# First token tile projected in plain fp32, second weight half one step on, modulation weighed behind the maximum, last item's sums on VectorE

## The chip, the cores and the metric

The kernel runs on the 8 cores of one Trainium2 chip, two dies of four cores. Each core does its own part with no exchange between cores. The metric is the device time of the slowest core, in microseconds (us).

## What is computed

Two transformer blocks, on x of shape (2, 2048, 512) and a conditioning vector per batch entry.

```
# block 0, on all tokens
ada = silu(cond) @ W_ada + b_ada            # six modulation vectors
x = rmsnorm(x) * scale1 * (1 + sc_msa) + sh_msa
q, k, v = split(x @ W_qkv + b_qkv)          # windows of 128 tokens, 8 heads of 64
o = softmax(rope(q) rope(k)^T / 8) v
x = res + g_msa * (o @ W_out + b_out)
x = x + g_mlp * ffn(modulated rmsnorm(x))   # 512 -> 2048 -> 512, gelu
# block 1
h = gamma * layernorm(x) + beta             # gamma, beta from cond
q, k, v = split(h @ Wqkv^T + bqkv)          # 16 heads of 32, over all 2048 tokens
o = softmax(q k^T) / sqrt(512) v
h1 = o @ Wp^T + bp + x
out = gamma * layernorm(h1) + beta + h1
```

A core owns one batch entry's keys and values (it does block 0 on all 2048 tokens) and, in block 1, the queries and outputs of its own 512 tokens.

## The kernel before, in words

Five phases follow one another in every engine's queue: `window_attention` (0 to about 315 us), `feed_forward`, `project_qkv`, `full_attention` (about 809 to 1012 us) and `output`. All engines run orders written out by hand; semaphores tie them.

A projection is three products (`triple`, L72 to L74): an operand is split into `hi`, its value rounded to the fast fp32r form, and `lo`, the rest, and hi*lo, lo*hi and hi*hi are summed. ScalarE rounds a weight part (`round_hi`, L139, 128x2048), VectorE takes the rest (`rest_lo`, L144); `split_rows` (L557, L559) does the same for the token tile. A product of plain fp32 operands shows as two MATMUL records per 128x512 instruction.

**Window attention.** 16 windows (w = 0 to 15) pass a pipeline of steps. In step s TensorE turns the rotated q and k of window s-2 (L697), projects q of window s-1, makes the scores of s-2 (`score`, L711, after it waits on `ol_done`), projects k and v of s-1, turns the probabilities of s-2 (L724, each half waits on `pr_done`), turns the token tile of window s (L685), makes the output projection of s-3, then p times v of s-2 (L745), then a modulation job if there is one (`job`, L666, L669). VectorE, in step s: the rest of the output (`ol`, L567), q bias (L576), maximum (L585, after the scores), k bias (L589), the normalised tile (L466), the softmax division in two halves (L597, L599), rotation (L605 to L609), v bias (L613), the rotated sum (L615), `split_rows`, gate and residual (L620, L625), `finish_job` and at the end `weigh`: four instructions (L549, L550) that weigh a part of W_ada, Wg or Wb by the conditioning vector. `WEIGH_AT` puts the six weighings in steps 1 to 6, `JOB_AT` the eight jobs in steps 2 to 9.

**The start.** The sync queue (SP) loads two token tiles, the two urgent W_ada parts (shift and scale of the first norm), the three 1 MB parts of W_qkv with the biases and tables between them, then the rest. ScalarE's queue loads token tiles 2 and 3. VectorE weighs the urgent parts, TensorE sums them (L651), VectorE makes the columns (the last instruction is L496) and ScalarE then modulates tile 0 (`affine`, L394). Ahead of that `affine`, ScalarE rounds weight part 0; its rest is split between GpSimd and VectorE (`first_rest`, L266).

**Full attention.** Four items of four heads, 16 key tiles (kt) each, over a ring of four probability buffers `prob`. For each kt: four scores (L1677), four exps on ScalarE (L1611), four p-times-v products (`values`, L1698). The softmax sums of a key tile are made in one of three ways: TensorE multiplies `prob` by a constant (`add_sums`, L1682, 8 records), or GpSimd (L1590) or VectorE (`add_up`, L1648) adds `prob` into an accumulator, which TensorE then reduces with one `add_sums`. `PE_SUMS`, `DVE_SUMS` and `POOL_SUMS` say which tile goes where. In the last item TensorE had (6, 9, 12, 14, 15), VectorE (2, 3) and GpSimd the other nine; TensorE reduced VectorE's accumulator at kt 10 and GpSimd's at kt 15. Beside the last item TensorE makes the first twelve pieces of the output projection, one in each kt from 4 on (`PIECE_AT`): nine triples, then three plain fp32 products with the identity (L1885).

Of the kernel before, what the change touches and what calls it, by code (L numbers as in the profile page):

```python
# [18 lines left out]
F32 = mybir.dt.float32  # L19
# [136 lines left out]
def window_attention(nc, whole, common, dram, x1, mods, ones_d, cols, ff_first, ff_rows, T):  # L156
# [6 lines left out]
    with ExitStack() as stack:  # L163
# [35 lines left out]
        xo = m.sb("xo", [P, 2, D])  # L199
        psum = common.psum  # L200
# [30 lines left out]
        weighed, job_mm, made, half_lo = s("weighed"), s("job_mm"), s("made"), s("half_lo")  # L231
# [7 lines left out]
        WEIGH_AT = {1 + i: i for i in range(len(PARTS))}  # L239
# [21 lines left out]

        def first_rest(eng, chunks, sem):

            eng.wait_ge(weights.hi_done, 1)
            c = wqkv[0]
            eng.tensor_tensor(c.lo[:, chunks], c.raw[:, chunks], c.hi[:, chunks].bitcast(F32), ALU.subtract).then_inc(sem, 1)  # L266
# [5 lines left out]
        def sync(sp, beside):  # L272
# [33 lines left out]
            weights.load(sp, 2)  # L306
            sp.dma_start(staged[0][:], part_source(G0)).then_inc(part_loaded[0], 16)
# [31 lines left out]
        def gpsimd(pool):  # L339
# [24 lines left out]
            first_rest(pool, slice(0, C // 2), half_lo)  # L364
# [3 lines left out]
        def scalar(act, beside):  # L368
# [14 lines left out]
            def affine(t, w0):  # L383
                wait(act, xt_mm, t + 1)

                wait(act, hl_done, t)
                if w0 == 0:
                    weights.round_hi(act, 0)
                    act.wait_ge(urgent_done, 3)
                if w0 == N:  # L390
                    act.wait_ge(made, MADE[2])
                scale, shift = (SCALE0, SHIFT0) if w0 < N else (SCALE1, SHIFT1)
                for c in range(C):
                    a = act.activation(hf[:, c], ps_x[:, c * P:(c + 1) * P], ACT.Identity,  # L394
                                       scale=column(cols, scale, c), bias=column(cols, shift, c))
# [43 lines left out]
            for t in range(FIRST):  # L439
                act.wait_ge(xn_done, t + 1)  # L440
                act.dma_start(xw[:, t], dram["x"][(t + FIRST) * P:(t + FIRST + 1) * P, :]).then_inc(x_loaded[t], 16)
# [11 lines left out]
        def vector(dve, beside):  # L453
# [43 lines left out]

            first_rest(dve, slice(C // 2, C), weights.lo_done)
# [54 lines left out]
            def split_rows(t, w0):  # L553
# [4 lines left out]
                wait(dve, hh_done, t + 1)  # L558
                dve.tensor_tensor(to_l, hf[:], to_h.bitcast(F32), ALU.subtract).then_inc(hl_done, 1)  # L559

            def step(s_):
# [9 lines left out]
                if live(w1, N):  # L571
# [5 lines left out]
                    if w1 == 0:  # L577
                        weights.rest_lo(dve, 2)
# [1470 lines left out]
```

## Time and profile before

| | us |
|---|---|
| median of three runs | 1045.92 |
| the three runs | 1033.63, 1151.23, 1045.92 |
| the profiled execution | 1031.82 |
| its span on the slowest core (core 1) | 1030.0 |
| spans of the eight cores | 1023.7 to 1030.0 |
| TensorE busy | 981.3 (95%) |
| VectorE busy | 617.1 (60%) |
| ScalarE busy | 423.3 (41%) |
| GpSimd busy | 325.9 (32%) |

A row of the timeline has the start, the duration, the engine, the line, the operation and the tiles; in brackets the idle time before it and what ended that. Two instructions of an engine may overlap by 0.1 us, since one starts while the other drains. TensorE's records overlap more, so its pace is read from starts. The view of the chain tells what the end of the run waited for, in order of time.

### The profile page before, as it was taken

To read this page: it belongs to the slowest core of one execution; us is meant where nothing else is said; L and a number is where in the kernel's file an instruction comes from. 1 tells how busy PE (TensorE), PEld (TensorE's weight loads), DVE (VectorE), ACT (ScalarE), POOL (GpSimd) and SP (SyncE) were. 2 spreads that over 40 slices of the span, in tenths; PEclk is the share of its full clock that TensorE was granted. 3 is DMA by queue.
4 is the path that set the end of the run, shared out by engine and by line. 5 is a ranking of instruction groups with operands and counts; after the bars stand their busy time and mean duration, and the time that the engine had idled before them with its cause. 6 is when DMAs were issued, how large, how long until landed. Compare 5 with 4: busy or idle time off the path is not lost.

```text
span 1030.0 us, 13392 instructions; the slowest of 8 cores (1023.7 to 1030.0 us)
## 1 busy us (share of the span) xinstructions
PE 981.3 (95%) x5045; PEld 717.7 (70%) x5045; DVE 617.1 (60%) x935; ACT 423.3 (41%) x1003; POOL 325.9 (32%) x217
## 2 busy tenths in 40 slices
PE   2899999999999999999999999999999999999997
PEld 2677787777877887888788788887788644444343
DVE  3787878688764554242424336447889867566604
ACT  2444444555653431221212122244432566666663
POOL 1111110112111132020202202032320499998892
PEclk9999999999999999999999999999999999999998
DMA  8704010412215501100110141187687307010101
GB/s 256 250 23 143 31 63 31 147 46 71 60 62 146 202 11 52 52 21 1 52 62 10 52 133 41 37 143 190 145 167 171 78 1 151 4 41 2 52 1 41
DMA packets 44106, 83.44 MB, mean 81 GB/s; under 512 B 4330, under 2 KB 4798, under 8 KB 43843
## 3 DMA queue, kind: packets, MB, share of 16 engines
q1 hardware_dynamic: 41636, 77.96, 27.7%
q10 hardware_dynamic: 2406, 4.63, 2.1%
q8 instruction: 40, 0.66, 0.3%
q14 instruction: 24, 0.20, 0.1%
HBM read 58.84 MB, written 15.80 MB: 72 GB/s over the span
## 4 chain that ended last, share of the span: by engine, by line
PE 80%; DVE 10%; DMA 4%; ACT 2%; issue 2%; SPq 1%; POOL 0%; DVEq 0%; ACTq 0%
PE psum L72 18%; PE psum L74 18%; PE psum L73 18%; PE psum L1677 6%; PE psum L1117 6%; PE psum L1698 5%; PE psum L1682 2%; DMA win_wqkv_raw<-in_w_qkv 2%; DMA all_kst<-qkv_fl 2%; PE psum L711 2%; PE psum L745 1%; PE psum L697 1%; PE psum L724 1%; ACT win_pr L424 1%; DVE all_mx L1136 1%
## 5 line engine op out<-in xcount | busy, mean ns | idle before, releaser
L1136 DVE TENSOR_REDUCE all_mx<-psum 128x1 f32<-128x512 f32 x256 | 161.6, 683 | 50.8 <-PE psum L1117 50.0
L1590 POOL TENSOR_TENSOR l_acc<-l_acc,l_prob 128x2048 f32<-128x2048 f32 x34 | 158.5, 4660 | 13.5 <-ACT l_prob L1611 9.6
L1611 ACT ACTIVATE l_prob<-psum 128x512 f32<-128x512 f32 x256 | 130.9, 614 | 64.1 <-PE psum L1677 63.7
L912 ACT ACTIVATE ff_g<-psum,l_cols 128x512 f32<-128x512 f32 x64 | 44.0, 689 | 246.7 <-PE psum L74 246.7
L948 DVE CAST ff_gh<-ff_g 128x512 fp32r<-128x512 f32 x64 | 34.8, 544 | 173.3 <-ACT ff_g L912 170.8
L72 PE MATMUL psum<-l_rows_hi,l_w_lo 128*128 128x512 f32 x208 | 82.7, 397 | 1.3 <-DVE l_w_lo L144 1.3
L72 PE MATMUL psum<-win_wqkv_hi,win_hl 128*128 128x512 f32 x192 | 80.9, 421 | 2.7 <-DVE win_hl L559 1.9
L73 PE MATMUL psum<-l_rows_lo,l_w_hi 128*128 128x512 f32 x208 | 81.3, 391 | 0.0
L74 PE MATMUL psum<-l_rows_hi,l_w_hi 128*128 128x512 f32 x208 | 81.3, 391 | 0.0
L73 PE MATMUL psum<-win_wqkv_lo,win_hh 128*128 128x512 f32 x192 | 77.5, 404 | 0.0
L74 PE MATMUL psum<-win_wqkv_hi,win_hh 128*128 128x512 f32 x192 | 77.2, 402 | 0.0
L1117 PE MATMUL psum<-all_kst,all_qst 96*128 96x512 f32 x192 | 74.6, 407 | 1.8 <-DVE all_mx L1136 0.9
L72 PE MATMUL psum<-ff_w_hi,ff_gl 128*128 128x512 f32 x192 | 75.7, 394 | 0.0
L74 PE MATMUL psum<-ff_w_hi,ff_gh 128*128 128x512 f32 x192 | 74.9, 390 | 0.0
L73 PE MATMUL psum<-ff_w_lo,ff_gh 128*128 128x512 f32 x192 | 74.7, 389 | 0.0
L348 POOL TENSOR_TENSOR win_var<-win_ss,all_eps 128x1 f32<-128x1 f32 x20 | 5.8, 288 | 215.6 <-ACT win_sq L381 215.6
L1677 PE MATMUL psum<-all_qst,all_kst 98*128 98x512 f32 x192 | 73.1, 427 | 0.8 <-ACT l_prob L1611 0.8
L424 ACT ACTIVATE win_pr<-psum,win_negmax 128x128 f32<-128x128 f32 x128 | 45.0, 378 | 57.5 <-DVE win_negmax L585 57.5
L1698 PE MATMUL psum<-l_prob,l_v 128*32 128x512 f32 x512 | 62.7, 595 | 0.0
L1677 PEld LDWEIGHTS psum<-all_qst,all_kst 98*128 98x128 f32 x192 | 34.7, 188 | 35.5 <-ACT l_prob L1611 26.5
L904 POOL TENSOR_TENSOR ff_xo<-ff_xo,ff_xres 128x512 f32<-128x512 f32 x16 | 20.7, 1322 | 100.2 <-DVE ff_xo L999 100.2
L893 POOL TENSOR_TENSOR ff_var<-ff_ss,all_eps 128x1 f32<-128x1 f32 x12 | 5.5, 462 | 143.5 <-ACT ff_xn L933 143.5
(227 smaller groups left out, 2127.4 us busy)
## 6 DMA issues: line engine op xcount, KB each, us to landing
ff_w_raw<-in_w_ff SPq DMA_DIRECT2D x5, 1024.0 KB, 17.2
win_xres<-in_x SPq DMA_DIRECT2D x16, 256.0 KB, 2.9
x<-win_xo SPq DMA_DIRECT2D x16, 256.0 KB, 2.0
ff_xw<-x SPq DMA_DIRECT2D x16, 256.0 KB, 2.6
ff_xres<-x SPq DMA_DIRECT2D x16, 256.0 KB, 4.6
x<-ff_xo SPq DMA_DIRECT2D x16, 256.0 KB, 2.0
qkv_xw<-x SPq DMA_DIRECT2D x16, 256.0 KB, 6.0
all_kst<-qkv_fh SPq DMA_DIRECT2D x16, 256.0 KB, 7.6
```

The costliest lines, as they stand in the source:

```text
L72: pe.matmul(out, lhs[1], rhs[0], start=start, stop=False)
L73: pe.matmul(out, lhs[0], rhs[1], start=False, stop=False)
L74: return pe.matmul(out, lhs[0], rhs[0], start=False, stop=stop)
L424: e = act.activation(pr[:, h], score(h), ACT.Exp, bias=negmax[:, 4 * (h % 2) + h // 2:4 * (h % 2) + h // 2 + 1], accum_out=sums[:, h:h + 1])
L912: act.activation(g[:, c_ % 2], ps_f[c_ % 2], ACT.Gelu_apprx_tanh, bias=cols[:, COL["b_ff1"] + c_:COL["b_ff1"] + c_ + 1]).then_inc(gelu_don ...
L948: dve.tensor_copy(gh[:, p], g[:, p]).then_inc(gh_done, 1)
L1117: pe.matmul(self.bank(at), qst[0:96, h, t * P:(t + 1) * P], kst[0:96, h, block * D:(block + 1) * D], start=True, stop=True).then_inc(self. ...
L1136: dve.tensor_reduce(self.mx[:, p, col:col + 1], self.bank(at), AX.X, ALU.max).then_inc(self.done, 1)
L1590: pool.tensor_tensor(a, first, prob[:, kt % RING], ALU.add).then_inc(pool_done, 1)
L1611: act.activation(prob[:, kt % RING, h], ps_st[:, count(item, U, HG * kt + h) % BANKS, :], ACT.Exp).then_inc(exp_done, 1)
L1677: pe.matmul(ps_st[:, n % BANKS, :], kst[item % 3][:, h, kt * P:(kt + 1) * P], qst[item % 3][:, h, :], start=True, stop=True).then_inc(scor ...
L1698: mm = pe.matmul(ps_o[HD * h:HD * h + HD, :], v[kt // 8][:, item, kt % 8, HD * h:HD * h + HD], prob[:, kt % RING, h, :], start=kt == 0, st ...
```

## The change

Four edits.

1. **Tile 0.** The q, k and v products of window 0 are made by `project_first`: four plain fp32 products each, from a tile `hf_first` (the memory of `xo`) and the raw weights, with no split of tile 0 or of the weights ahead. `first_rest` goes, on GpSimd and VectorE; so does the rounding ahead of the first `affine`. Tile 1 is turned after the first product. VectorE's rests move into step 1 (part 0 and tile 1 behind the q bias, parts 1 and 2 at the end of the step), those of the output weight from step 1 to step 2.
2. **Loads.** Weight part 1 is loaded ahead of the bias. Token tiles 2 and 3 are loaded by SP behind weight part 2 (each behind a wait on `xn_done`), no more by ScalarE's queue.
3. **Weighing.** `weigh` stands behind the maximum, not at the end of the step, and runs in steps 2 to 7.
4. **Last item.** VectorE adds key tiles 0 to 13 (13 adds), GpSimd none, TensorE sums tiles 14 and 15 and reduces VectorE's accumulator once, behind the last score.

```diff
-        WEIGH_AT = {1 + i: i for i in range(len(PARTS))}
+        WEIGH_AT = {2 + i: i for i in range(len(PARTS))}
...
             weights.load(sp, 0)
+            weights.load(sp, 1)
             sp.dma_start(bqkv[:].rearrange("p a b -> p (a b)"), ...).then_inc(const_loaded, 16)
-            weights.load(sp, 1)
             sp.dma_start(cos[:], dram["cos"]).then_inc(const_loaded, 16)
             sp.dma_start(sin[:], dram["sin"]).then_inc(const_loaded, 16)
             weights.load(sp, 2)
+            for t in range(FIRST):
+                sp.wait_ge(xn_done, t + 1)
+                sp.dma_start(xw[:, t], ...).then_inc(x_loaded[t], 16)
...
-            first_rest(pool, slice(0, C // 2), half_lo)
...
-                wait(act, hl_done, t)
+                wait(act, hl_done, t - 1)
                 if w0 == 0:
-                    weights.round_hi(act, 0)
                     act.wait_ge(urgent_done, 3)
...
+                to = hf_first if w0 == 0 else hf
...
             for t in range(FIRST):
-                act.wait_ge(xn_done, t + 1)
-                act.dma_start(xw[:, t], ...).then_inc(x_loaded[t], 16)
-            for t in range(FIRST):
                 affine(t, t)
-                weights.round_hi(act, t + 1)
+                weights.round_hi(act, t)
+            weights.round_hi(act, 2)
             for s_ in range(STEPS):
                 step(s_)
-                if s_ == 1:
+                if s_ == 2:
                     weights.round_hi(act, 3)
...
-            first_rest(dve, slice(C // 2, C), weights.lo_done)
...
                     dve.tensor_tensor(qk[:, 0:D], ps_mm[:, 0, :], bqkv[:, 0, :], ALU.add).then_inc(qkv_out, 1)
                     if w1 == 0:
-                        weights.rest_lo(dve, 2)
+                        weights.rest_lo(dve, 0)
+                        split_rows(1, 1)
...
                                       negate=True).then_inc(max_done, 1)
+                if s_ in WEIGH_AT:
+                    weigh(WEIGH_AT[s_])
...
                     dve.tensor_tensor(qkr[:], qkr[:], rot[:], ALU.add).then_inc(rope_done, 1)
+                    if w1 == 0:
+                        weights.rest_lo(dve, 1)
+                        weights.rest_lo(dve, 2)
...
-                if s_ in WEIGH_AT:
-                    weigh(WEIGH_AT[s_])
-
-            for t in range(FIRST):
-                split_rows(t, t)
-                if t == 0:
-                    weights.rest_lo(dve, 1)
+                if s_ == 2:
+                    weights.rest_lo(dve, 3)
...
+            def project_first(n):
+
+                pe.wait_ge(weights.loaded[n], 16)
+                pe.wait_ge(affine_done, 1)
+                for c in range(C):
+                    mm = pe.matmul(ps_mm[:, n % 2, :], hf_first[:, c, :], wqkv[n].raw[:, c, :], start=c == 0, stop=c == C - 1)
+                mm.then_inc(qkv_mm, 1)
...
+                if w1 == 0:
+                    project_first(0)
+                    turn(1)
+                elif live(w1, N):
...
+                if w1 == 0:
+                    project_first(1)
+                    pe.wait_ge(qkv_out, 1)
+                    project_first(2)
+                elif live(w1, N):
...
-    PE_SUMS = [(4, 6, 9, 12, 15)] * END + [(6, 9, 12, 14, 15)]
-    DVE_SUMS = [()] * END + [(2, 3)]
+    PE_SUMS = [(4, 6, 9, 12, 15)] * END + [(KT - 2, KT - 1)]
+    DVE_SUMS = [()] * END + [tuple(range(KT - 2))]
...
-                if item == END and kt == POOL_END:
-                    wait(pe, pool_done, POOL_AT[ITEMS])
-                    add_sums(acc[:, END % 2], False, False)
-                if item == END and kt == DVE_END:
-                    wait(pe, dve_done, DVE_OPS)
-                    add_sums(acc[:, (END + 1) % 2], False, False)
...
+            wait(pe, dve_done, DVE_OPS)
+            add_sums(acc[:, END % 2], False, False)
             wait(pe, exp_done, count(END, U, U))
             add_sums(prob[:, (KT - 1) % RING], False, True).then_inc(sum_mm, 1)
             values(END, KT - 1)
```

The counts that other waits use follow (`hl_done` is one lower everywhere, since tile 0 is no longer split).

## Rows read from the trace of the kernel before

**Rows 1.** The profile's page: busy line, and GB/s in 40 equal slices.
```profile
PE 981.3 (95%) x5045; PEld 717.7 (70%) x5045; DVE 617.1 (60%) x935; ACT 423.3 (41%) x1003; POOL 325.9 (32%) x217
...
GB/s 256 250 23 143 31 63 31 147 46 71 60 62 146 202 11 52 52 21 1 52 62 10 52 133 41 37 143 190 145 167 171 78 1 151 4 41 2 52 1 41
```

**Rows 2.** Timeline of 0 to 60 us: the start up to the first triple.
```profile
21.18 1.91 ACT L139 ACTIVATE win_wqkv_hi<-win_wqkv_raw 128x2048 fp32r<-128x2048 f32 x1 [14.13 <-DMA win_wqkv_raw<-in_w_qkv]
21.19 0.16 DVE L496 SCALAR_TENSOR_TENSOR l_cols<-l_cols 128x4 f32<-128x4 f32 x1
...
23.00 1.49 ACT L394 ACTIVATE win_hf<-psum,l_cols 128x128 f32<-128x128 f32 x4
...
27.62 0.79 PE L72 MATMUL psum<-win_wqkv_hi,win_hl 128*128 128x512 f32 x1 [1.90 <-DVE win_hl L559]
...
28.55 1.91 ACT L139 ACTIVATE win_wqkv_hi<-win_wqkv_raw 128x2048 fp32r<-128x2048 f32 x1 [4.06 <-DMA win_wqkv_raw<-in_w_qkv]
```

**Rows 3.** The chain of 0 to 60 us: start, duration, what the end waited for.
```profile
28.84 0.43 PE psum L74
...
32.62 0.24 PE psum L74
...
41.71 1.10 PE psum L697 x8
...
47.15 1.09 PE psum L711 x16
```

**Rows 4.** DMA issues of 0 to 60 us: size of one, median us to landing.
```profile
win_xw<-in_x ACTq DMA_DIRECT2D x2, 256.0 KB, 9.6
```

**Rows 5.** A stretch of 3.38 us; the column after POOL is the granted clock.
```profile
42.82:46.20 3.38, 3.38 (x9) 2.62 (x9) 3.31 (x4) 1.28 (x4) 1.94 (x2) 0.52 0.99 306
```

**Rows 6.** Timeline of VectorE in step 3 (65 to 99 us).
```profile
65.29 1.22 DVE L585 TENSOR_REDUCE win_negmax<-psum 128x8 f32<-128x1024 f32 x1 [0.75 <-PE psum L711]
68.28 0.69 DVE L589 TENSOR_TENSOR win_qk<-psum,win_bqkv 128x512 f32<-128x512 f32 x1 [1.77 <-PE psum L74]
...
77.56 0.49 DVE L549 TENSOR_SCALAR l_w_raw_hi<-l_w_raw_hi,win_silu 128x512 f32<-128x512 f32 x1
...
80.33 0.68 DVE L567 TENSOR_TENSOR win_ol<-psum,win_oh 128x512 fp32r<-128x512 f32 x1
...
82.36 1.23 DVE L585 TENSOR_REDUCE win_negmax<-psum 128x8 f32<-128x1024 f32 x1 [0.75 <-PE psum L711]
```

**Rows 7.** The chain of 110 to 190 us: steps 8 and 9.
```profile
150.98 1.09 PE psum L711 x16
...
157.89 0.87 PE psum L724 x8
...
167.76 1.09 PE psum L711 x16
```

**Rows 8.** Stretches of the last item, columns as in rows 5.
```profile
976.75:979.56 2.81, 2.81 (x16) 1.39 (x15) 0.00 (x0) 2.04 (x5) 2.67 (x2) 1.00 0.00 0
...
988.86:993.40 4.54, 4.54 (x32) 1.92 (x31) 0.00 (x0) 2.08 (x5) 4.02 (x1) 1.00 0.00 0
```

**Rows 9.** The chain of 940 to 1030 us.
```profile
998.49 0.86 PE psum L1885 x2
...
1011.22 1.11 PE psum L1682 x8
```

**Rows 10.** Timeline of TensorE: the sums of key tile 14.
```profile
1006.36 1.06 PE L1682 MATMUL psum<-l_prob,all_scale 128*32 128x512 f32 x8
```

**Rows 11.** Timeline of VectorE before and in the last item.
```profile
953.97 6.56 DVE L144 TENSOR_TENSOR l_wp_lo<-l_wp_raw,l_wp_hi 128x2048 fp32r<-128x2048 f32 x1
966.18 3.38 DVE L1621 RECIPROCAL psum<-psum 128x256 f32<-128x256 f32 x2 [5.66 <-PE psum L1682]
...
971.23 2.29 DVE L1648 TENSOR_TENSOR l_acc<-l_prob 128x2048 f32<-128x2048 f32 x1 [0.94 <-ACT l_prob L1611]
```

**Rows 12.** Timeline of GpSimd: its last four adds of the third item.
```profile
943.56 21.39 POOL L1590 TENSOR_TENSOR l_acc<-l_acc,l_prob 128x2048 f32<-128x2048 f32 x4 [1.94 <-ACT l_prob L1611]
```

More of the change, by code:

```diff
@@ L199, in window_attention @@
         xo = m.sb("xo", [P, 2, D])
+        hf_first = xo[:, 0].rearrange("p (c t) -> p c t", c=C)
         psum = common.psum
@@ L230, in window_attention @@
         part_loaded = [s(f"part_loaded{n}") for n in range(6)]
-        weighed, job_mm, made, half_lo = s("weighed"), s("job_mm"), s("made"), s("half_lo")
+        weighed, job_mm, made = s("weighed"), s("job_mm"), s("made")
         STEPS = N + 4
@@ L260, in window_attention @@
         AT0 = {w: t for t, w in enumerate(ORDER)}
[L262 to L266, printed above, removed]
         def score(h):
@@ L306, in sync @@
             weights.load(sp, 2)
+            for t in range(FIRST):
+                sp.wait_ge(xn_done, t + 1)
+                sp.dma_start(xw[:, t], dram["x"][(t + FIRST) * P:(t + FIRST + 1) * P, :]).then_inc(x_loaded[t], 16)
             sp.dma_start(staged[0][:], part_source(G0)).then_inc(part_loaded[0], 16)
@@ L557, in split_rows @@
                 dve.tensor_copy(to_h, hf[:]).then_inc(hh_done, 1)
-                wait(dve, hh_done, t + 1)
+                wait(dve, hh_done, t)
                 dve.tensor_tensor(to_l, hf[:], to_h.bitcast(F32), ALU.subtract).then_inc(hl_done, 1)
@@ L627, in step @@
                     finish_job(JOB_AT[s_])
-                if s_ in WEIGH_AT:
-                    weigh(WEIGH_AT[s_])
-            for t in range(FIRST):
-                split_rows(t, t)
-                if t == 0:
-                    weights.rest_lo(dve, 1)
+                if s_ == 2:
+                    weights.rest_lo(dve, 3)
             for s_ in range(STEPS):
                 step(s_)
-                if s_ == 1:
-                    weights.rest_lo(dve, 3)
         def tensor(pe, beside):
@@ L672, in project @@
             def project(w, p, n):
-                if w == 0:
+                if w == 1:
                     weights.wait_split(pe, n)
-                    pe.wait_ge(half_lo, 1)
                 for c in range(C):
@@ L698, in step @@
                         mm.then_inc(qkt_mm, 1)
-                if live(w1, N):
-                    wait(pe, hl_done, AT0[w1] + 1)
+                if w1 == 0:
+                    project_first(0)
+                    turn(1)
+                elif live(w1, N):
+                    wait(pe, hl_done, AT0[w1])
                     wait(pe, qkv_out, 3 * w1)
@@ L754, in tensor @@
             urgent_parts()
-            turn(1)
             for s_ in range(STEPS):
@@ L760, in tensor @@
                     beside(pe, 2)
-        more = dict(qkv_mm=(qkv_mm, 3 * N), gated=(gated_done, N), prt_out=(prt_out, 2 * N), rows=(hl_done, N + K),
+        more = dict(qkv_mm=(qkv_mm, 3 * N), gated=(gated_done, N), prt_out=(prt_out, 2 * N), rows=(hl_done, N + K - 1),
                     affine=(affine_done, N + K), x1=(x1_done, N), weights=next_weights, sems=m.sems)
@@ L1527, in full_attention @@
     assert LOOK_AT[-1] == len(looks.slots)
-    PE_SUMS = [(4, 6, 9, 12, 15)] * END + [(6, 9, 12, 14, 15)]
-    DVE_SUMS = [()] * END + [(2, 3)]
+    PE_SUMS = [(4, 6, 9, 12, 15)] * END + [(KT - 2, KT - 1)]
+    DVE_SUMS = [()] * END + [tuple(range(KT - 2))]
     POOL_SUMS = [[k for k in range(KT) if k not in PE_SUMS[i] + DVE_SUMS[i]] for i in range(ITEMS)]
-    POOL_AT = [sum(len(k) - 1 for k in POOL_SUMS[:i]) for i in range(ITEMS + 1)]
-    POOL_END, DVE_END = KT - 1, 10
+    POOL_AT = [sum(max(len(k) - 1, 0) for k in POOL_SUMS[:i]) for i in range(ITEMS + 1)]
     DVE_OPS = len(DVE_SUMS[END]) - 1
@@ L1641, in add_up @@
                 if kt == mine[1]:
-                    wait(dve, sum_mm, END)
+                    wait(dve, sum_mm, END - 1)
                     first = prob[:, mine[0] % RING]
@@ L1646, in add_up @@
                     wait(dve, dve_done, dve_after(kt) - 1)
-                    first = acc[:, (END + 1) % 2]
-                dve.tensor_tensor(acc[:, (END + 1) % 2], first, prob[:, kt % RING], ALU.add).then_inc(dve_done, 1)
+                    first = acc[:, END % 2]
+                dve.tensor_tensor(acc[:, END % 2], first, prob[:, kt % RING], ALU.add).then_inc(dve_done, 1)
             dve.wait_ge(*before.more["cleared"])
```

4 lines of the change are left out of this document (1 added, 3 removed).

## The prediction

> **What bounds the kernel now.** I read first the busy line of the page: TensorE is busy for 95% of the span, no other engine for more than 60% [rows 1]. So only TensorE's own work, or a wait of TensorE, can move the end, and the three places of the change must each be read for that. Next I read the timeline and the chain of the first 50 us, the one stretch where TensorE is mostly idle: the first triple starts at 27.62 [rows 2] and window 0's q and k are turned at 41.71 [rows 3]. Then the steps of the window phase, by the starts of the scores (L711), and beside them VectorE's timeline, which shows who waits for whom. Last, the last item of the full attention by stretches: every stretch there is TensorE busy to the hundredth, with ScalarE at 2.04 of 2.81 us [rows 8], so a product taken out of it shortens it.
>
> The profiled execution took 1031.82 us, the lowest of the three runs 1033.63 and their median 1045.92. The three spread by 11%, so the sum below stands against the profiled execution.
>
> **Part 1, tile 0 and the loads.** *When it starts.* Before, ScalarE rounded weight part 0 (21.18, 1.91 us), then modulated tile 0 (23.00 to 24.49), then VectorE split the tile, and the triple began at 27.62. The columns were ready at 21.19 + 0.16 = 21.35 [rows 2]. Now the modulation (1.49) follows the columns at once, and the raw weights are there (they released the rounding at 21.18): the first plain product can start at 21.35 + 0.05 + 1.49 = 22.9. Token tiles 2 and 3 leave ScalarE's queue, where each took 9.6 us to land while the urgent parts were coming in [rows 4]. They are 0.5 MB, at 256 GB/s [rows 1] 2.0 us of the load path, so the columns can come 0 to 2.0 us earlier. I take 0.4, near the lower end, since most of these bytes move after the urgent ones: start 22.5. DMA: Bandwidth & Descriptors of the Trainium skill (Queues, rings and completion order) says that each DMA engine takes turns between the queues it has work for, packet by packet. By that the two tiles took an equal turn with the urgent parts while both were queued, and the gain would lie nearer to 2.0 than to 0.4, the end 1.5 us earlier. The landing time of 9.6 agrees as far as it goes.
>
> *What it costs.* Plain fp32 at full clock takes 0.86 us for a 128x128 by 128x512 product (two records) [rows 9]; a triple takes 3 x 0.24. So the twelve products are dearer on TensorE at full clock: 12 x 0.86 = 10.3 against 36 x 0.24 = 8.6. The pace at the start is not full: triples came every 0.43 us from 27.62 and every 0.24 from about 32.3 [rows 2, 3]. 0.43 is the pace of the 1.2 GHz level: it shows again in a stretch where the granted clock is 0.52 [rows 3, 5]. At that level a plain product takes 2 x 0.86 = 1.72. I let the slow stretch last as before, 4.6 us: 22.5 to 27.1 makes 2.7 products, the other 1.3 take 1.1 us, and q is ready at 28.3. Turning tile 1 takes 0.5, k four products 3.45 (to 32.3), v 3.45 (to 35.8). All at the low level would be 12 x 1.72 = 20.6, all at the high one 10.3: 33.3 to 44.2.
>
> *What must be there.* Part 1 landed at 28.55 [rows 2] and now has the bias and the two token tiles no longer ahead of it, and is wanted at 28.8. Part 2 follows before 32.3. VectorE: q bias at 28.4, rest of part 0 (2.29, the price of a 128x2048 add [rows 11]) to 31.2, split of tile 1 to 32.3, k bias to 33.0, rotation 2.3 to 35.3; it is not late for v at 35.9. v bias and the rotated sum end 2.1 us after v, as they did before (39.6 to 41.7), so window 0 is turned at 38.0 and not at 41.71: **-3.7 us**. Behind it the rests of parts 1 and 2 (2 x 2.2) end at 42.4, while the q product of window 1 ends, and the scores start, at 47.15 - 3.7 = 43.45 [rows 3]. So they are covered with 1 us to spare; without that cover up to 1 us of them would show. The rounding of the output weight and GpSimd's half leave the path and give nothing themselves.
>
> **Part 2, the weighing.** It takes 80.33 - 77.56 = 2.77 us of VectorE. Between the end of the maximum and the k bias VectorE idles 1.77 us in each step [rows 6]. Placed there it delays the k bias and what follows by 2.77 + 0.1 - (68.28 - 66.43) = about 1.0, say 0.9 since instructions overlap by 0.1. The halves of the softmax division end 6.0 and 6.85 us after the start of the scores; TensorE wants them at 6.91 (157.89 - 150.98 [rows 7]) and 7.35. With 0.9 more the first is on time and the second late by 0.4 to 0.5. TensorE has nothing else queued ahead of it, so a step with a weighing costs 16.78 (a step of TensorE's own length, 150.98 to 167.76 [rows 7]) + 0.45 = 17.23. Before, VectorE closed such steps: the weighing stood ahead of L567, which the scores wait for, and a step took 17.07 (65.29 to 82.36 [rows 6]). VectorE's own cycle falls to 17.07 - 2.77 + 0.9 = 15.2, so it does not bind, except in step 2, which gets the rest of the output weight at its end: 47.15 to 64.1 was 16.95, less 2.77, plus 0.9, plus 2.29 = 17.4. From the scores of step 2 to those of step 8 it was 150.98 - 47.15 = 103.83; now 17.4 + 5 x 17.23 = 103.5: **-0.3 us**. The bounds: without the late half -2.6; with the delay in full (0.9 a step) +2.
>
> **Part 3, the last item.** TensorE's sums of tiles 6, 9 and 12 and its reduction at kt 10 go. A kt without one takes 2.81, the stretch with two 4.54, so one is (4.54 - 2.81)/2 = 0.86 [rows 8], four are 3.4. ScalarE needs 2.04 a kt and does not take over. At kt 15 the sums of tile 14 start at 1006.36 [rows 10] and those of tile 15 at 1011.22 [rows 9]: 4.86 us, in which stood the sums, a wait for GpSimd (0.27), the reduction of its accumulator (0.9), p times v, two scores and two exps. Now the first, the last three, and nothing else: 0.9 + 0.95 + 0.5 + 1.15 = 3.5; VectorE's accumulator is reduced while ScalarE makes the last two exps. That is 1.35 more: **-4.8 us**.
>
> The price is on VectorE: 13 adds of 128x2048. The only one in the trace took 2.29 [rows 11], alone. The nearest dear row is L144 at 953.97, the same size, 6.56 us beside GpSimd's adds [rows 11], which took 21.39/4 = 5.35 each there [rows 12]. GpSimd has no add left in this item, and its last one of item 2 ends at 943.56 + 21.39 = 964.95 [rows 12], just before the exps of key tile 1 are done (965.1, where its first add of this item began), so I take 2.2 (2.29 less the overlap). VectorE has besides 3.38 of reciprocals [rows 11] and three small instructions, 5.5 in all. It ends the adds of the first tiles late (tile 4 at about 979.3, its exps done at 974.0), catches up at 0.6 a kt by kt 8, and then adds tile 13 some 2.2 behind its exps, before kt 15. ScalarE waits for the add of tile kt-4: tile 4 is wanted free at about 983.5. Nothing shows. GPSIMD Engine Reference of the Trainium skill (Specifications) says that GpSimd shares its SBUF interfaces with VectorE and collides with VectorE instructions that read two SBUF operands. The pair 6.56 and 2.29 agrees; by that rule too the adds run at 2.29 once GpSimd is silent, and any of them that ran beside it would cost up to 4 us more, spread over both.
>
> **Sum.** 1031.8 - 3.7 - 0.3 - 4.8 = 1023.0. The rest (feed-forward, projections, the first three items, the tail) is untouched and goes by TensorE's own work, so an earlier start arrives at the end whole.
>
> **The rivals.**
> - *The plain products stay at 1.2 GHz.* For: the pace of 0.43 was seen for 4.6 us and again after the pause at 40 us [rows 3, 5]. Against: other plain products ran at full pace. Then v ends at 44, window 0 is turned at 46.2, +4.5 for part 1: 1031.8 + 4.5 - 0.3 - 4.8 = 1031.2, no change. 0.10.
> - *Part 1 gives little*: VectorE, with 4.4 us of rests behind the rotated sum and 2.3 at the end of step 2, or a load moved behind others, takes over, and step 2's scores start where they did; only part 3 counts: 1027. For: the margin is 1 us. 0.15.
> - *More than counted*: full clock from the second product, columns 2 us earlier, the late half hidden: -6.5 - 2.6 - 4.8 gives 1018. 0.10.
> - *Slower: the adds on VectorE become the bound.* The chain is 965.1 + 13a + 5.5; TensorE wants its end at about 1005.5. At a = 2.2 it is there early (it follows the exps); it decides from a = 2.7 on, and eats the rest of the gain from a = 3.4. At the 5.35 of GpSimd's adds [rows 12] it ends at 1040.2, 34.7 late: 1057.7, slower by 2.5%. Against: the row of 2.29. 0.03.
>
> **How the numbers follow.** The forecast (1023, by itself 1020 to 1026) has 0.62, the rivals 0.10, 0.15, 0.10 and 0.03. For 8 in 10 the range must take in 1018 and 1031; since the few runs before had none below 1033.63, 1.8 over the profiled one, and a median well above, I let it reach from 1017 to 1035. A measurement of this kernel can tell about 2% from no change. The forecast is 0.9% and all cases but the last lie within 2%, that one is the 0.03 for slower. The spread of the runs leaves 0.05 for faster, taken from the forecast and the third rival, and 0.92 stays within.
>
> **What would show it.** Part 1: first plain product at 22.5, v ready at 35.8, L697 of window 0 at 38.0, scores of step 2 at 43.5. Part 2: six steps of 17.2 to 17.4 with TensorE waiting 0.4 before the second half of L724, and none before L711. Part 3: 2.81 us a kt from kt 5 to 11, adds of 2.2 to 2.3 us, 3.5 us from the sums of tile 14 to those of tile 15. Wrong it would be by slow products past 27, by VectorE at work when TensorE waits in step 2, or by adds above 2.7 us.

## The result and the profile after

The changed kernel takes 1023.91 us (median of 20 runs), the kernel before 1031.05 (20 runs, the three of the table among them). The ratio is 0.9918, 95% interval 0.9899 to 0.9937: 0.8% or about 8.5 us faster (the medians of all runs lie 7.1 apart). The interval leaves out 1, and the change is under the 2% from which a kernel is called faster here. The ratio leaves out the slow runs, in which the cores of one die ran at a lower clock; they reach 1155 us for the kernel before and 1099 us for the changed one.

The profiled execution has a span of 1021.1 us on its slowest core against 1030.0, so 8.9 less. The busy line of the page after: TensorE is busy for as long as before (981.3) though 44 of its records are gone, VectorE 24.8 us more (617.1) and GpSimd 42 us less (325.9) [rows 1].

```profile
span 1021.1 us, 13313 instructions; the slowest of 8 cores (1017.5 to 1021.1 us)
PE 981.2 (96%) x5001; PEld 713.0 (70%) x5001; DVE 641.9 (63%) x945; ACT 424.0 (42%) x1003; POOL 283.9 (28%) x208
```

The start, from the timeline of 0 to 52 us (the rows that answer to rows 2): the columns are ready at 20.63, the plain products start at 22.38, not at 27.62.

```profile
20.47 0.16 DVE L491 SCALAR_TENSOR_TENSOR l_cols<-l_cols 128x4 f32<-128x4 f32 x1
20.73 1.51 ACT L391 ACTIVATE win_xo<-psum,l_cols 128x128 f32<-128x128 f32 x4 [11.98 <-DVE l_cols L491]
...
22.38 6.57 PE L678 MATMUL psum<-win_wqkv_raw,win_xo 128*128 128x512 f32 x8 [2.21 <-ACT win_xo L391]
...
29.23 7.03 PE L678 MATMUL psum<-win_wqkv_raw,win_xo 128*128 128x512 f32 x16
...
36.29 0.69 DVE L609 TENSOR_TENSOR win_v<-psum,win_bqkv 128x512 f32<-128x512 f32 x1 [0.28 <-PE psum L678]
```

What to see: the first four products (eight records) take 6.57 us, the next eight 7.03. The same work runs at 1.64 us a product and then at 0.86. The granted clock in the records reads 1.00 over both, so that the first ran at the 1.2 GHz level is read from its pace. The chain of the same kernel has the marks of rows 3 and 7, 3.5 us earlier at the turn of window 0 and at the scores of step 2, but only 3.0 us earlier at those of step 8 (150.98 before).

```profile
38.17 1.74 PE psum L697 x8
...
43.66 1.11 PE psum L714 x16
...
147.99 1.09 PE psum L714 x16
```

The turn of window 0 takes 1.74 us here and 1.09 on five of the eight cores. On cores 0, 5 and 6 the pace fell a second time, behind the wait of 1.92 us ahead of it (as in rows 5 on core 1 of the kernel before), and they reach the scores of step 2 some 23.1 us after the columns, the other five 20.6 to 21.2. The slowest cores of the two profiles both have it, so the -3.5 compares like with like.

One cost of the old start stands in no row shown so far. The split of tile 0 began at 24.52 with an instruction of 2.31 us, which takes 0.42 us for every later tile. It ran beside GpSimd's half of the rest of part 0, and the first triple waits for what stands behind it. It is the same on all eight cores. GpSimd's row first, then VectorE's, both of the kernel before:

```profile
23.17 3.38 POOL L266 TENSOR_TENSOR win_wqkv_lo<-win_wqkv_raw,win_wqkv_hi 128x1024 fp32r<-128x1024 f32 x1 [15.17 <-ACT win_wqkv_hi L139]
```

```profile
24.52 2.31 DVE L557 CAST win_hh<-win_hf 128x512 fp32r<-128x512 f32 x1 [0.17 <-ACT win_hf L394]
```

So of the 5.2 us by which TensorE's first product of window 0 comes earlier, 1.9 are what this collision had added to the split. The change takes it away together with the split.

A weighing in its new place (VectorE's timeline, step 4, answers to rows 6): it starts as the maximum ends, and the k bias no longer waits for TensorE.

```profile
79.53 1.22 DVE L579 TENSOR_REDUCE win_negmax<-psum 128x8 f32<-128x1024 f32 x1 [0.41 <-PE psum L714]
80.67 0.48 DVE L542 TENSOR_SCALAR l_w_raw_hi<-l_w_raw_hi,win_silu 128x512 f32<-128x512 f32 x1
81.18 2.33 DVE L543 SCALAR_TENSOR_TENSOR l_w_raw_hi<-l_w_raw_hi,win_silu 128x512 f32<-128x512 f32 x3
83.42 0.68 DVE L585 TENSOR_TENSOR win_qk<-psum,win_bqkv 128x512 f32<-128x512 f32 x1
```

The last item: a stretch of one key tile (columns as in rows 5), with VectorE busy for 2.79 of 2.82 us where it had 0.00, then VectorE's adds and TensorE's end of the item (rows 8 to 11).

```profile
970.25:973.07 2.82, 2.82 (x17) 1.40 (x15) 2.79 (x3) 2.07 (x5) 0.00 (x0) 1.00 0.00 0
```

```profile
961.28 2.29 DVE L1653 TENSOR_TENSOR l_acc<-l_prob 128x2048 f32<-128x2048 f32 x1 [4.56 <-ACT l_prob L1616]
...
973.38 19.05 DVE L1653 TENSOR_TENSOR l_acc<-l_acc,l_prob 128x2048 f32<-128x2048 f32 x8
992.81 2.29 DVE L1653 TENSOR_TENSOR l_acc<-l_acc,l_prob 128x2048 f32<-128x2048 f32 x1 [0.37 <-ACT l_prob L1616]
995.80 2.29 DVE L1653 TENSOR_TENSOR l_acc<-l_acc,l_prob 128x2048 f32<-128x2048 f32 x1 [0.70 <-ACT l_prob L1616]
1003.89 0.96 DVE L1837 RECIPROCAL out_rec<-psum 128x128 f32<-128x128 f32 x1 [5.79 <-PE psum L1687]
```

```profile
999.13 1.06 PE L1687 MATMUL psum<-l_prob,all_scale 128*32 128x512 f32 x8
...
1001.65 1.06 PE L1687 MATMUL psum<-l_acc,all_scale 128*32 128x512 f32 x8
1002.66 1.07 PE L1687 MATMUL psum<-l_prob,all_scale 128*32 128x512 f32 x8
```

An add takes 2.20 us in a row (973.38 to 992.4 for eight and a gap) and the last ends at 998.1, 3.6 us before TensorE wants it. From the sums of tile 14 to those of tile 15 it is 1002.66 - 999.13 = 3.5 us; it was 4.9 [rows 9, 10].

Read from mark to mark, on the slowest core of each profile and as the mean of the eight cores:

| stretch | before | after | difference | mean of the cores |
|---|---|---|---|---|
| 0 to the scores of step 2 | 47.15 | 43.66 | -3.5 | -4.1 (45.08, 41.00) |
| six steps, to the scores of step 8 | 103.83 | 104.33 | +0.5 | +0.2 (104.25, 104.46) |
| to the first score of the last item | 806.09 | 805.28 | -0.8 | |
| to the first reciprocal of the output | 55.38 | 50.62 | -4.8 | -5.3 (55.96, 50.63) |
| to the end | 17.55 | 17.21 | -0.3 | |

The -5.3 of the mean is not all the change's. Before, three of the eight cores take 56.9 us for the item and five 55.37; at its start the granted clock of the three was 0.72 to 0.73 over 6 us, and that of core 1, one of the five, 1.00. In the changed kernel's profile no core has that, in most other profiles with the same last item (below) one or two of eight do. The -4.8 compares two cores without it.

The -0.8 of the third line is one transfer, which both kernels wait for between two phases. It is the same code; the first row is of before, the second of after.

```profile
318.70 5.21 DMA ff_xw<-x
```

```profile
315.76 4.41 DMA ff_xw<-x
```

### The profile page after: what moved, and what is told of

Its sections match the earlier page's. It is cut to its first block, busy times and chain, and to the rows that moved or that the text cites. A ratio compares the mean times of both kernels' runs of the same rounds, so it can differ in the third digit from the quotient of the medians.

```text
span 1021.1 us, 13313 instructions; the slowest of 8 cores (1017.5 to 1021.1 us)
## 1 busy us (share of the span) xinstructions
PE 981.2 (96%) x5001; PEld 713.0 (70%) x5001; DVE 641.9 (63%) x945; ACT 424.0 (42%) x1003; POOL 283.9 (28%) x208
## 3 DMA queue, kind: packets, MB, share of 16 engines
q1 hardware_dynamic: 41924, 78.48, 28.3%
## 4 chain that ended last, share of the span: by engine, by line
PE 83%; DVE 8%; DMA 4%; issue 2%; ACT 2%; SPq 1%; DVEq 0%; ACTq 0%
PE psum L72 18%; PE psum L74 18%; PE psum L73 17%; PE psum L1682 7%; PE psum L1123 6%; PE psum L1703 6%; PE psum L1687 2%; DMA all_kst<-qkv_fl 2%; PE psum L714 2%; PE psum L752 2%; PE psum L697 1%; PE psum L678 1%; DMA l_rows_raw<-in_w_ada 1%; PE psum L731 1%; DVE win_pr L595 1%
## 5 line engine op out<-in xcount | busy, mean ns | idle before, releaser
L1595 POOL TENSOR_TENSOR l_acc<-l_acc,l_prob 128x2048 f32<-128x2048 f32 x27 | 126.4, 4681 | 7.6 <-ACT l_prob L1616 4.1
L72 PE MATMUL psum<-win_wqkv_hi,win_hl 128*128 128x512 f32 x180 | 74.7, 415 | 0.0
L73 PE MATMUL psum<-win_wqkv_lo,win_hh 128*128 128x512 f32 x180 | 71.7, 398 | 0.0
L74 PE MATMUL psum<-win_wqkv_hi,win_hh 128*128 128x512 f32 x180 | 71.6, 398 | 0.0
L72 PE MATMUL psum<-l_rows_hi,ff_w_lo 128*128 128x512 f32 x128 | 50.0, 391 | 0.0
L74 PE MATMUL psum<-l_rows_hi,ff_w_hi 128*128 128x512 f32 x128 | 49.9, 390 | 0.0
```

The costliest lines, as they stand in the source:

```text
L72: pe.matmul(out, lhs[1], rhs[0], start=start, stop=False)
L73: pe.matmul(out, lhs[0], rhs[1], start=False, stop=False)
L74: return pe.matmul(out, lhs[0], rhs[0], start=False, stop=stop)
L1595: pool.tensor_tensor(a, first, prob[:, kt % RING], ALU.add).then_inc(pool_done, 1)
```

## The experiments

All are edits of the changed kernel, except where the text says that the kernel before was edited. Starts, step lengths and the last item are means over the eight cores of the profiled execution; starts and lengths are read from TensorE's timeline (step 2 of the changed kernel is 17.35 there and 17.28 in the chain).

| kernel | ratio to before, interval | scores of step 2 | six steps | steps 2, 3, 4 | last item |
|---|---|---|---|---|---|
| before | 1 | 45.08 | 104.25 | 17.01, 17.46, 17.28 | 55.96 |
| changed | 0.9918 (0.9899 to 0.9937) | 41.00 | 104.46 | 17.35, 17.38, 17.50 | 50.63 |
| weighing back | 0.996 (0.9919 to 1.0001) | 40.48 | 110.77 | 22.05, 18.95, 17.28 | |
| before + weighing | 0.9955 (0.9914 to 0.9996) | 44.34 | 103.41 | 16.00, 17.39, 17.78 | |
| sums back | 0.9927 (0.9893 to 0.9961) | 41.00 | 104.71 | 17.35, 17.38, 17.68 | 55.57 |
| start and loads back | 0.9952 (0.9937 to 0.9968) | 44.21 | 103.20 | 16.00, 17.39, 17.55 | |
| loads back | 0.9933 (0.9911 to 0.9954) | 39.90 | 104.62 | 17.34, 17.39, 17.65 | |
| weighing cut | 0.9882 (0.9813 to 0.9951) | 41.45 | 103.00 | 18.00, 18.05, 16.72 | |
| cut, but for part 1 | 0.9887 (0.9873 to 0.9900) | 40.15 | 101.30 | 16.97, 17.38, 16.73 | 51.05 |
| the same, products without use | 0.9884 (0.9866 to 0.9902) | 39.74 | | | |

### Part 3 undone

```diff
-    PE_SUMS = [(4, 6, 9, 12, 15)] * END + [(KT - 2, KT - 1)]
-    DVE_SUMS = [()] * END + [tuple(range(KT - 2))]
+    PE_SUMS = [(4, 6, 9, 12, 15)] * END + [(6, 9, 12, 14, 15)]
+    DVE_SUMS = [()] * END + [(2, 3)]
```

The waits and reductions that go with them came back too.

> The changed kernel with part 3 alone undone: the last item's sums by TensorE, VectorE and GpSimd as before. Theory A (five groups of sums of 0.86 to 1.0 us and GpSimd's last wait come back on TensorE): 4.8 us slower than the changed kernel, 1028.7 us, 0.9965 of the kernel before. Rival B (the gain is GpSimd's silence, which lets other engines go faster, in the exps or VectorE's reciprocals, and not TensorE's products): the stretch without a sum differs from 2.82 us.

The item grew by 4.8 us on a core like the slowest (55.38 again) and by 4.9 on the mean: theory A. The whole kernel was 1026.98 us, 3 us over the changed one and not 4.8; the six steps and the start are like the changed kernel's, and the rest is within what the profiles of one kernel differ by. The stretch without a sum is 2.81 before [rows 8] and 2.82 after, so rival B is out: GpSimd's silence made TensorE's stretch no shorter.

### When VectorE's adds become the bound

```diff
+                if kt >= 4:
+                    dve.tensor_tensor(acc[:, (END + 1) % 2, 0:K], acc[:, (END + 1) % 2, 2:2 + K], acc[:, (END + 1) % 2, 2:2 + K], ALU.add)
                 dve.tensor_tensor(acc[:, END % 2], first, prob[:, kt % RING], ALU.add).then_inc(dve_done, 1)
```

K is 1 in the first of the two kernels and 2 in the second.

> The changed kernel with one more VectorE instruction of 128x512 (0.6 us, into an idle accumulator) ahead of each of the ten adds of key tiles 4 to 13, so that an add costs 2.8 us. The rival of the prediction by which VectorE's adds become the bound said that this decides from 2.7 us an add on. In the changed kernel the ten adds start at 973.38 and are wanted at 1001.65, 20.1 us after the first start of the item's adds would allow 2.83 each: so the last add ends about when TensorE wants it and the item grows by 0 to 1 us. Theory A: as said. Rival B (the extra work slows ScalarE or TensorE as well, by memory or semaphores): the item grows by 2 us and more.

> The same with an instruction of 128x1024 (1.13 us), an add costing 3.35 us. Theory A (the chain of adds sets the item's end): ten adds of 3.35 from 973.4 end at 1006.9 against 1001.65, so the item grows by about 5.3 us, the whole gain of part 3, and TensorE waits in the middle of the item for exps whose buffer is not free. Rival B (the ring of four buffers gives no slack): growth of more than 5.5 us, since each late add also delays the exps three tiles on.

Measured: the item took 52.14 us on seven cores (one had 53.70), 1.5 more than in the changed kernel, and 59.18 on all, 8.5 more; the expectations had 0 to 1 and 5.3 (the first one's 20.1 us, from 973.38 to 1001.65, should be 28.3). With the gap that a semaphore leaves between the two instructions a tile cost 3.0 and 3.53 us, not 2.8 and 3.35, and both ends follow from that: ten tiles from 972.1 end at 1002.0, ten from 972.7 at 1007.9. TensorE's timeline shows the wait, first of the cheaper, then of the dearer kernel:

```profile
1002.02 1.07 PE L1689 MATMUL psum<-l_acc,all_scale 128*32 128x512 f32 x8 [1.57 <-DVE l_acc L1655]
```

```profile
1007.94 1.94 PE L1689 MATMUL psum<-l_acc,all_scale 128*32 128x512 f32 x8 [5.28 <-DVE l_acc L1655]
1009.65 1.93 PE L1689 MATMUL psum<-l_prob,all_scale 128*32 128x512 f32 x8
```

The second group shows a cost that no theory had: after 5.28 us of waiting the groups of eight behind start every 1.71 us instead of every 0.88 (1002.02 to 1002.90 in the cheaper kernel), at a granted clock of 0.50. Counted from the start of the item, the accumulator's sums come 7.0 us later than in the changed kernel, and from there to the first reciprocal it takes 3.8 us instead of 2.2: 8.5 in all. Rival B's wait is there as well, ScalarE's exps of four key tiles waited up to 1.47 us for an add; but the adds ran one behind the other all the time, so that wait moved their end no further. The rival of the prediction is real. It decides already at 3.0 us an add; the adds take 2.2, and at 3.53 the gain of the part is gone and 3.8 us more. The two ratios (0.9786 and 0.9867) are not used, since the runs of the kernel before that stand beside them have a median of 1045.94; only the stretches are compared.

### The weighing back at the end of the step

```diff
-        WEIGH_AT = {2 + i: i for i in range(len(PARTS))}
+        WEIGH_AT = {1 + i: i for i in range(len(PARTS))}
...
                                       negate=True).then_inc(max_done, 1)
-                if s_ in WEIGH_AT:
-                    weigh(WEIGH_AT[s_])
...
                 if s_ in JOB_AT:
                     finish_job(JOB_AT[s_])
+                if s_ in WEIGH_AT:
+                    weigh(WEIGH_AT[s_])
```

> The changed kernel with part 2 alone undone: the weighing at the end of steps 1 to 6 again. Theory A (VectorE closes the steps again, and step 2 would hold the weighing and the rest of the output weight, 2.8 + 2.3 us, behind a step 1 that already ends with 4.5 us of rests): step 2 takes about 20.3 instead of 17.3 us, steps 3 to 7 together 86.9 instead of 87.05, so 1026.8 us, 0.996 of the kernel before. Rival B (the moved weighing only costs its 0.6 us a step and frees nothing): step 2 stays, 1023.4 us, 0.992.

Theory A in kind, more in size: six steps took 6.3 us more. Step 2 took 22.05 us (expected 20.3), and step 3 18.95 instead of 17.4. Of the 1.75 us too many in step 2, 1.1 are a collision that the expectation did not have: on all eight cores the rest of the output weight took 3.35 us, where it takes 2.29 in the changed kernel, beside an add of GpSimd's. Core 3, GpSimd's row and then VectorE's:

```profile
58.56 1.53 POOL L358 TENSOR_TENSOR win_xres<-win_xres,win_gbias 128x512 f32<-128x512 f32 x1
```

```profile
58.88 3.35 DVE L144 TENSOR_TENSOR win_wout_lo<-win_wout_raw,win_wout_hi 128x2048 fp32r<-128x2048 f32 x1
```

TensorE's timeline says why step 3 was long:

```profile
62.98 2.08 PE L714 MATMUL psum<-win_qkt 64*128 64x128 f32 x16 [5.10 <-DVE win_ol L560]
```

It waited 5.10 us for VectorE, and the sixteen records behind took 2.08 us, where they take 1.16 elsewhere; the granted clock was 0.50 in these 2.08 us. So the pace had fallen. Part 2 is what pays for part 1: without it step 2 is 4.7 us longer and the six steps 6.3.

### Part 2 alone on the kernel before

The weighing behind the maximum and in steps 2 to 7, in the kernel before.

> The kernel before with part 2 alone: the weighing behind the maximum, steps 2 to 7. Theory A (step by step VectorE's cycle falls to 15.1 us in step 2, TensorE's late second half makes the other five 17.4): 102.1 us for six steps against 103.8, so 1.7 us faster, 1029.3 us, 0.998 of the kernel before. Rival B (part 2 by itself costs the 0.5 us by which the six steps grew in the changed kernel): 1031.6, 1.0005.

The six steps took 103.4 us against 104.25, 0.8 faster: between the two. Step 2 fell by 1.0 (to 16.00, expected 15.1; TensorE's own work and the late softmax set it then). The others were 17.4 and 17.46 and one, step 4, 17.78. The 17.78 is a collision: on four cores step 4 took 17.4, on the other four 18.0 to 18.35, and there GpSimd's add of the residual's bias ran when the weighing began. On three of them the weighing's first instruction took 1.09 to 1.44 us, where it takes 0.48 otherwise. In the changed kernel two cores have it too, which makes its step 4 17.50 on the mean. Core 7, GpSimd's row first, then VectorE's:

```profile
81.01 1.29 POOL L360 TENSOR_TENSOR win_xres<-win_xres,win_gbias 128x512 f32<-128x512 f32 x1 [1.92 <-DMA win_xres<-in_x]
```

```profile
81.50 1.09 DVE L549 TENSOR_SCALAR l_w_raw_hi<-l_w_raw_hi,win_silu 128x512 f32<-128x512 f32 x1
```

### The start and the loads back

The kernel before with parts 2 and 3, which is the changed one without part 1 and without the loads.

> Part 1 and the loads undone, parts 2 and 3 kept. Theory A (plain products and the dropped split bring the scores of step 2 forward by 3.5 us behind the modulation's columns, the loads another 0.5): scores of step 2 on the mean of the eight cores at 45.1 instead of 41.0, and 1028 us less 0.7 for the six steps as in the kernel before with part 2 alone: about 1026 us, 0.995 of the kernel before. Rival B (the start's gain is in the loads, and the plain products only break even): scores at 41.5 to 42.

The scores of step 2 came at 44.21, and 25.6 us after the start of the columns' last instruction. Over the eight profiles with plain products (those of the table but the last, and the two of the adds) that distance is 20.5 to 21.8, over the three without 24.8 to 25.6: 4.0 us between the two means. Theory A holds, with one correction that the next run makes. What the 4.0 us are made of is shown only in part: 1.9 are the collision of the split with GpSimd (its 2.31 us instruction stands in all three profiles without plain products), and no run keeps the triples and takes GpSimd's half away. By an estimate from the rows, VectorE would then make the whole rest (2.29 us instead of 1.22) and split tile 0 in 1.1 us, and the first triple would start 1.1 us earlier than before: most of the 4.0 would still be the plain products'.

### The loads back

```diff
             weights.load(sp, 0)
-            weights.load(sp, 1)
             sp.dma_start(bqkv[:]..., ...)
+            weights.load(sp, 1)
...
             for t in range(FIRST):
+                act.wait_ge(xn_done, t + 1)
+                act.dma_start(xw[:, t], ...).then_inc(x_loaded[t], 16)
+            for t in range(FIRST):
                 affine(t, t)
```

> The loads' order alone undone: the q bias ahead of weight part 1, token tiles 2 and 3 from ScalarE's queue. Theory A (the loads gave the 0.5 us by which the last of the modulation's columns came earlier, mean of the cores 19.76 before, 19.22 after): columns at 19.8, and the k product, which wants part 1 at 26 to 29, waits up to 1 us more on some cores; scores of step 2 at 41.5 to 42.0 on the mean of the cores instead of 41.0. Rival B (the order of the loads is without effect): 41.0. Rival C (k waits for part 1, which landed at 28.55 before): scores at 43 and more.

The last instruction of the columns started at 18.67, earlier than in the changed kernel (19.22), and the scores at 39.90 instead of 41.00. Neither theory A nor C; rival B, no effect, is the nearest. Kernels with the new order had the columns at 18.93 to 19.89, those with the old order at 18.66, 18.67, 19.57 and 19.76: the order gives nothing that shows through this spread. Its ratio (0.9933, of two runs) is not told apart from the changed kernel's either.

### The weighing cut in two

```diff
-                    weigh(WEIGH_AT[s_])
+                    weigh(WEIGH_AT[s_], range(2, C))
...
+                if s_ + 1 in WEIGH_AT:
+                    weigh(WEIGH_AT[s_ + 1], range(2))
```

The first line stands behind the maximum, the added two at the end of the step; `weigh` takes the chunks as an argument.

> The changed kernel with the weighing cut in two: its first two instructions at the end of the step before, the last two (1.3 us) behind the maximum, where VectorE idles 1.77 us. Theory A (the six steps are longer than 16.8 only because the softmax division comes 0.9 us late): the k bias is no longer late, TensorE does not wait at the second half of the turned probabilities, steps 3 to 7 take 16.8 instead of 17.4 and step 2 about 17.0: 3.2 us faster than the changed kernel, 1020.7 us, 0.989 of the kernel before. Rival B (the late half is covered and the steps are longer for another reason, such as the work VectorE has in all): no change, 1023.9, 0.992.

Steps 4 to 7 took 16.72 to 16.78, as theory A says: the 0.7 us was the late softmax division and nothing else. But step 2 took 18.0 (expected 17.0) and step 3 18.05, so the six steps gained 1.5 us and not 3.2. TensorE waited 2.45 us at the end of step 2, and the stretch behind has a granted clock of 0.67, between the two levels (columns as in rows 5). The eight cores make the cause plain: on seven the pace fell and step 3 took 18.2, on core 0 the granted clock stayed at 1.00 behind the same wait and step 3 took 16.73.

```profile
60.55 1.16 PE L716 MATMUL psum<-win_qkt 64*128 64x128 f32 x16 [2.45 <-DVE win_ol L560]
```

```profile
60.55:64.00 3.45, 3.45 (x22) 2.87 (x23) 2.67 (x4) 0.99 (x6) 0.38 (x1) 0.67 0.00 0
```

### The weighing cut, but for part 1

```diff
-                    weigh(WEIGH_AT[s_], range(2, C))
+                    weigh(WEIGH_AT[s_], range(0 if s_ == 3 else 2, C))
...
-                if s_ + 1 in WEIGH_AT:
+                if s_ + 1 in WEIGH_AT and s_ != 2:
```

> The cut weighing again, but the second part (of step 3) is weighed whole behind the maximum of step 3, so that nothing is added to the end of step 2. Theory A (in the cut version TensorE waited 2.45 us for VectorE at the end of step 2, its pace fell to 0.43 us a product, and step 3 took 18.3; all later steps were 16.7): step 2 falls from 17.3 to about 16.0, step 3 is 17.4, the other four 16.75, so 100.4 us for the six against 104.3 in the changed kernel: 3.9 us faster than it, 1020.0 us, 0.988 of the kernel before. Rival B (step 3 was long for another reason than the slow pace): step 3 stays near 18.3, 1021.5 us.

1019.83 us median. Step 3 was 17.38 and the rest 16.75, so the slow pace it was; step 2 fell to 17.0 only, since VectorE's start of it now has the first half of part 0 ahead of the q bias. The six steps are 101.3, 3.2 under the changed kernel's (expected 3.9) and 1.7 under those of the weighing cut in two. Slowest spans: 1016.9 against 1021.1 in both of these. By the ratios it is just told apart from the changed kernel (at most 0.9900 against at least 0.9899) and not from the one cut in two (0.9882).

### Products without use in the start

```diff
+                    for _ in range((7, 5)[n]):
+                        pe.matmul(ps_s[:, 0, 0:P], common.ident[:], ones[:], start=True, stop=True)
```

They stand behind each of the two groups of urgent sums; the semaphore of the sums is given ahead of them.

> The same, and twelve products without use (plain fp32, 128x128 by 128x128, into an idle bank) on TensorE while it would wait in the start: seven between the two urgent sums, five behind them. Theory A (the q product of tile 0 takes 6.6 us on the slowest core instead of 3.45 because TensorE stands still for 3.1 and 2.2 us before it): the q product starts at full pace and takes 3.5 to 4 us, k follows at once, but the q bias waits for the last table to land (about 27 to 28 us), so the scores of step 2 come 2 us earlier on most cores: 1018 us. Rival B (the products without use don't raise the pace, or the loads set k and v): 1020.

Four rows of core 3, TensorE and then VectorE:

```profile
14.93 3.33 PE L651 MATMUL psum<-win_ones,all_ident 128*128 128x128 f32 x14
...
19.62 2.48 PE L651 MATMUL psum<-win_ones,all_ident 128*128 128x128 f32 x10
21.97 3.99 PE L683 MATMUL psum<-win_wqkv_raw,win_xo 128*128 128x512 f32 x8
```

```profile
26.47 0.69 DVE L569 TENSOR_TENSOR win_qk<-psum,win_bqkv 128x512 f32<-128x512 f32 x1 [6.24 <-DMA win_sin<-in_sin]
```

The q product took 3.99 us there, and 4.7 on the mean of the cores against 6.0 in the kernel without these products. The scores came 19.85 us after the columns on the mean, against 21.1: 1.3 us, not 2. The eight profiles without such products had 20.5 to 21.8. The load that the expectation named holds one core of the eight: on core 3 the q bias waits for the last table, on the others still for TensorE. As a whole the kernel is not told apart from the one without (0.9884 and 0.9887); of its profile only the start is used.

## Why the prediction was right, and where not

**The total** was forecast at -8.8 (1023.0) and measured at -8.9 in the span, 1023.91 in the median. 1.1 us of it come from places that the change does not touch, a shorter wait for a transfer (0.8) and a shorter tail (0.3), and make up for two terms that were too favourable (0.2 and 0.8). That the sum came within 0.1 is luck; the places and most of the sizes are not.

**Part 1** (-3.7): right on its path, -3.5 on the slowest core. The first plain product was put at 22.5 and came at 22.38, v ready at 35.8 and came at 36.27, window 0 turned at 38.0 and came at 38.17, the scores at 43.45 and came at 43.66. Its first mis-sized term is the slow stretch, taken over from before as 4.6 us: the whole q product ran at 1.64 us a product, 6.57 us, and q was ready at 28.95 instead of 28.3. The path was right, but the reading of what it replaced was short: the 1.9 us that the split lost beside GpSimd stand nowhere in it. The other term that failed is the 0.4 us for the loads. The columns did come 0.5 earlier on the mean, but they come as early with the old order; by the rule of DMA: Bandwidth & Descriptors in the Trainium skill, of engines that take turns between queues, up to 1.5 us more were held possible, and no run here shows them.

**Part 2** (-0.3): wrong in sign, +0.5 on the slowest core, +0.2 on the mean. Step 2 was right (17.4 forecast, 17.28 and 17.35 measured). The step that failed is "a step with a weighing costs 16.78 + 0.45 = 17.23": it costs 17.39, 0.16 more in each of five. The late half was taken to cost 0.45. It starts where it was put (7.85 us after the scores; 7.35 + 0.45 = 7.80), but a half that starts behind a wait takes 0.66 us and not half of 0.87:

```profile
67.98 0.66 PE L731 MATMUL psum<-all_ident,win_pr 128*128 128x128 f32 x4
68.79 0.66 PE L731 MATMUL psum<-all_ident,win_pr 128*128 128x128 f32 x4 [0.16 <-DVE win_pr L595]
```

So the turn of the next tile, 7.78 us after the scores before (158.76 in the chain, scores at 150.98), starts 8.45 after (86.84, scores at 78.39): 0.67 us. The rows of the chain, of before and of after:

```profile
158.76 0.44 PE psum L685 x4
```

```profile
86.18 0.66 PE psum L731 x4
86.84 0.44 PE psum L685 x4
```

That this and nothing else lengthens the steps is shown by the cut weighing, where they are 16.72 to 16.78. Of the signs named for this part one was missed too: "none before L711". At the end of step 2 TensorE waits for VectorE, on every core:

```profile
60.94 1.16 PE L714 MATMUL psum<-win_qkt 64*128 64x128 f32 x16 [1.27 <-DVE win_ol L560]
```

**Part 3** (-4.8): right, 55.38 to 50.62, four groups of 0.86 and the end at kt 15, 3.5 us as put. The adds took 2.2 and ended 3.6 us early. GpSimd had ended its last add by the time, so the collision named with the Trainium skill's GPSIMD Engine Reference did not occur in this part. It occurred where it had not been looked for: in part 2 (a weighing's first instruction beside GpSimd's add, up to 1.44 us instead of 0.48) and in the start of the kernel before (the split of tile 0, 2.31 us instead of 0.42).

**The rivals.** The plain products at the low level throughout (0.10): k and v ran at 0.86, out. VectorE taking over in step 2 (0.15): it does close step 2, but after the 17.4 that were counted; the margin of 1 us held (VectorE waited 1.18 us for the q product of window 1 behind the rests). More than counted (0.10): the q product ran slow to its end and the late half showed, out. The slower one (0.03): its place and mechanism are right, its price was not met.

## What to carry to other kernels

Where one engine is busy nearly all the time, a change is worth what it takes off that engine plus the waits of that engine it ends, and work moved to another engine is free up to a point that can be computed. Behind that point it costs its lateness (1.5 us at 3.0 us an add), and where the wait was long, 5.3 us here, more than that, since the pace fell behind it. Before crediting a new form with all of a gain, look whether the old one ran beside another engine: 1.9 us of the old start were a collision. When work is moved into a gap, compare it with the gap and move the part that fits: 2.8 us into 1.8 cost 0.7 a step, 1.3 us into the same gap nothing. A start that comes down to a few microseconds is best compared as a distance between two marks on all cores, since its absolute place wanders by 1 us and more from run to run.

## What the runs showed of the hardware

- Four 128x128 transposes take 0.44 us inside a row of eight (0.87) and 0.66 when they start behind a wait.
- How TensorE's pace followed a wait, by cores: behind 1.27 us (changed kernel, end of step 2) and 1.57 us (adds at 3.0 us) it fell on none of eight; behind 1.83 us (kernel before, end of step 2) on two, cores 2 and 6, granted clock 0.69 in the 3.6 and 3.4 us behind it; behind 1.92 us (changed kernel, ahead of the turn of window 0) on three; behind 2.45 us (weighing cut in two) on seven; behind 5.1 to 5.3 us on all, granted clock 0.50. TensorE: Matmul & The Clock Gate in the Trainium skill (Part 1) names idle time as what lets the clock fall to half; these rows agree.
- A VectorE instruction with one tensor operand in SBUF (128x512, 0.48 us) took 1.09 us beside GpSimd's add, a cast of the same size 2.31 instead of 0.42, a 128x2048 difference of two operands 3.35 instead of 2.29. GPSIMD Engine Reference in the Trainium skill (Specifications) names such a collision for VectorE's two-port modes and for instructions with two SBUF inputs; the numbers fit it.
